# Causal decayed attention regrouped by 128 tokens of both sequences, in a fused attention and expert layer

**Trace summary.** One profiled execution on the slowest core, in us unless ns is written; L12 is line 12 of the kernel. 1 busy time (PEld: TensorE's weight loads), 2 busy tenths in 40 slices (PEclk: granted clock), 3 DMA queues, 4 the chain that ended last, 5 costly groups with the idle time before them and its releaser, 6 DMA issues.

```text
span 65.2 us, 1195 instructions; the slowest of 8 cores (63.3 to 65.2 us)
## 1 busy us (share of the span) xinstructions
PE 51.1 (78%) x332; PEld 43.1 (66%) x332; DVE 41.7 (64%) x122; ACT 38.6 (59%) x131; POOL 38.2 (59%) x62
## 2 busy tenths in 40 slices
PE   0070399775999990599999999999999999999700
PEld 0030389420568340389989999998999999999600
DVE  0040049997999999998999893688382024265250
ACT  5311002538996158556749689995565866959620
POOL 6505000679999997199760032699538977897000
PEclk9999999999999999955899999999999999999999
DMA  0736989993000000000000000000000000000202
GB/s 0 220 92 140 304 286 326 305 338 95 1 0 0 0 0 0 0 5 0 5 10 0 0 0 0 0 0 0 5 0 10 0 0 0 0 0 10 80 1 80
DMA packets 2214, 3.77 MB, mean 58 GB/s; under 512 B 512, under 2 KB 1536, under 8 KB 2208
## 3 DMA queue, kind: packets, MB, share of 16 engines
q1 hardware_dynamic: 2208, 3.70, 18.4%
HBM read 3.43 MB, written 0.26 MB: 57 GB/s over the span
## 4 chain that ended last, share of the span: by engine, by line
PE 52%; DVE 20%; DMA 11%; issue 5%; ACT 3%; SPq 3%; POOL 2%; DVEq 0%; ACTq 0%; POOLq 0%
DMA rot<-in_rotation 11%; PE bank_a L565 6%; PE bank_s L565 5%; PE bank_c L421 5%; PE bank_s L472 4%; DVE qs L794 3%; PE bank_u L497 3%; PE bank_u L499 3%; PE bank_u L498 3%; PE bank_c L552 3%; SPq L391 3%; DVE dp L808 2%; DVE qk L774 2%; POOL ln_r L982 2%; PE bank_g L497 2%
## 5 line engine op out<-in xcount | busy, mean ns | idle before, releaser
L724 POOL TENSOR_TENSOR kv<-qk,v 128x512 f32<-128x512 f32 x6 | 6.7, 1143 | 5.9 <-ACT v L601 5.8
L457 PE MATMUL bank_s<-kv,mask 128*128 128x512 f32 x16 | 8.5, 637 | 1.7 <-POOL kv L724 1.3
L700 ACT ACTIVATE cbc<-bank_c 128x256 f32<-128x256 f32 x16 | 6.1, 383 | 4.0 <-PE bank_c L552 3.9
L945 DVE TENSOR_TENSOR hid<-bank_u,part 128x256 f32<-128x256 f32 x8 | 3.4, 425 | 7.1 <-PE bank_a L565 4.1
L1068 POOL TENSOR_TENSOR part<-sil,cbc 128x256 f32<-128x256 f32 x8 | 5.8, 731 | 1.1 <-ACT cbc L700 1.1
L1068 POOL TENSOR_TENSOR hid<-part,cbc 128x256 f32<-128x256 f32 x8 | 5.8, 734 | 0.8 <-ACT cbc L700 0.6
L457 PEld LDWEIGHTS bank_s<-kv,mask 128*128 128x128 f32 x16 | 2.5, 192 | 5.6 <-POOL kv L724 2.4
L565 PE MATMUL bank_a<-d_centred,hid 128*128 128x128 f32 x36 | 6.2, 274 | 0.0
L497 PE MATMUL bank_u<-xm_hi,w_up 128*128 128x256 f32 x18 | 5.8, 323 | 0.0
L552 PE MATMUL bank_c<-comb_t,sel 128*128 128x256 f32 x16 | 5.3, 330 | 0.0
L565 PE MATMUL bank_s<-d_centred,hid 128*128 128x128 f32 x36 | 5.3, 274 | 0.0
(11 more groups left out here) (173 smaller groups left out, 163.6 us busy)
## 6 DMA issues: line engine op xcount, KB each, us to landing
d_in<-in_downs SPq DMA_DIRECT2D x1, 640.0 KB, 7.9
g_in<-in_gates SPq DMA_DIRECT2D x1, 584.0 KB, 9.8
u_in<-in_ups SPq DMA_DIRECT2D x1, 576.0 KB, 11.0
rot<-in_rotation SPq DMA_DIRECT2D x1, 512.0 KB, 7.0
x<-in_x SPq DMA_DIRECT2D x2, 128.0 KB, 3.0
x<-in_x SPq DMA_DIRECT2D x1, 256.0 KB, 6.6
result<-x SPq DMA_DIRECT2D x2, 128.0 KB, 1.8
w_in<-in_qk SPq DMA_DIRECT2D x1, 192.0 KB, 2.6
```

Source lines behind the costliest of these rows:

```text
L457: m = mm(bank_state[h][:, :], before, kv[b][r][h][:, :], start=(r == 0), stop=(r == R - 1))
L700: activate(cbc[j][:, :], bank_c[:, 0:N], Copy).then_inc(sems["cbc_done"], 1)
L724: return engine.tensor_tensor(kv[b][r][h][:, :].rearrange("p (h u v) -> p h u v", u=DH, v=DH), k.unsqueeze(3).broadcast_to([P, HH, DH, DH] ...
L945: tt(dst[:, :], bank_up[(b * UNITS + n) % 2][:, 0:N], other[:, :], ALU.mult).then_inc(up_used(b, n)[0], 1)
```

**Starting point.**

| | us |
|---|---|
| median of 3 runs (lowest, highest) | 67.06 (67.02, 67.65) |
| profiled execution, its own time | 66.96 |
| its span, core 6, the slowest | 65.2 |
| busy: PE, DVE, ACT, POOL | 51.1, 41.7, 38.6, 38.2 |
| load of rotation, 512 KB: issued, on its way | 2.59, 7.02 |
| last stretch 61.0 to 65.2: PE, DVE, ACT busy | 0.58, 1.03, 1.25 |

**Task.**

```python
# x: (16, 256, 128); H = 16 heads of 8 channels; scale[h] = 1 - 2**(-5-h)
def attn(x):
    Q, K, V = (einsum('bsd,hud->bshu', x, W) for W in (WQ, WK, WV))
    Q, K = xpos_rotate(Q), xpos_rotate(K)
    QKD = einsum('bihd,bjhd->bhij', Q, K) * decay(scale)      # scale**(i-j) where i >= j, else 0
    return group_norm(einsum('bhij,bjhd->bihd', QKD, V), gamma, beta, H) @ WO
def ffn(x):   # 16 experts of 64, the best two by router score, and a shared one of 128
    combine = softmax_of_top2(x @ router_w.T + router_bias)
    hidden = silu(x @ gate_k) * (x @ up_k)                    # for each expert k
    return sum_k(combine_k * (hidden @ down_k)) + shared(x)
x = x + layernorm(attn(layernorm(x)))
x = x + layernorm(ffn(layernorm(x)))
```

**Modification.** A group is now 128 tokens of both sequences: group 0 the first half of each, group 1 the second; `r` is the sequence. The triangle includes the diagonal, so there are no near terms; group 1 adds the whole sum of group 0's `kv` through a matmul with ones (`carry`). `kv` is laid out with the summed index innermost, and all four sums run on VectorE. Keys are rotated before queries, group 1's keys on GpSimd. Keys and queries stay unscaled by the first norm; v is scaled by 1/(variance + eps), and the eps of the head norm is multiplied by the same token's variance. The means of WO and the down weights are taken out by matmuls with the centring matrix. Loads are split and reordered (w with wv in it, x0, rotation of group 0's keys, of its queries, masks, x1, rotation of group 1, then the expert weights). The order of the stages changes with it.

```diff
-        prefix.1.1.1 project_out.0.0 project_out.0.1 reduce_pe.1.0 warm.1 warm.1 ... (20 warm.1 in all)
+        carry.0.0 prefix.1.0.0 carry.0.1 prefix.1.0.1 turn_ret.0.0 turn_ret.0.1 carry.1.0 project_out.0.0 project_out.0.1
+        prefix.1.1.0 carry.1.1 prefix.1.1.1 warm.1 warm.1 warm.1 warm.1 turn_xm.0.0 turn_xm.0.1 warm.1 warm.1
+        warm.1 route.0 gate.0.0
+        gate.0.1 gate.0.2 gate.0.3 up.0.0 gate.0.4 up.0.1 gate.0.5 up.0.2 turn_comb.0
...
+        x_shift.0 outer_dve.0.0.1 rotate.0.1 rotate_sum.0.1 x_stats.1 x_aggr.1 apply.0.0 x_recip.1 reduce.0.0
+        apply.0.1 head_var.0.0 reduce.0.1 head_recip.0.0 scale_heads.0.0 head_var.0.1 head_recip.0.1 scale_heads.0.1
+        rotate.1.1 rotate_sum.1.1 x_eps.1 x_shift.1 y_recip.0.0 first_residual.0.0 y_recip.0.1 first_residual.0.1
...
+        norm_x1.0.1 xm_high_dve.0.0 xm_low.0.0 xm_high_dve.0.1 xm_low.0.1 apply.1.0 logits.0
+        best.0 best_index.0 score_gap.0 index_float.0 one_hot.0 apply.1.1 reduce.1.0 hidden.0.0 hidden.0.1
+        reduce.1.1 hidden.0.2 head_var.1.0 head_var.1.1 head_rstd.1.0 hidden.0.3 head_rstd.1.1
+        head_rstd.1.2 head_rstd.1.3 hidden.0.4 head_rstd.1.4 head_rstd.1.5
+        head_rstd.1.6 hidden.0.5 head_rstd.1.7 head_rstd.1.8 scale_heads.1.0
+        scale_heads.1.1 hidden.0.6 hidden.0.7 hidden.0.8
...
-                m = mm(bank_state[h][:, :], before, kv[b][r][h][:, :], start=(r == 0), stop=(r == R - 1))
+                m = mm(state[r][:, half(h)], upto_now, kv[b][r][h][:, :], start=(b == 0), stop=True)
...
+            def carry(r, h):
+                pe.wait_ge(sems["pads_ready"], 1)
+                pe.wait_ge(sems["qs_done"], r + 1)
+                mm(state[r][:, half(h)], ones[:, :], kv[0][r][h][:, :], start=True, stop=False)
+            def centre_rows(i):
...
+                for k in range(first, last):
+                    m = mm(bank_m[:, tile(k - first)], d_in[:, tile(k)], centre, start=True, stop=True)
...
+                tt(qs[r][:, :].rearrange("p (h v u) -> p h v u", v=DH, u=DH),
+                   state[r][:, :].rearrange("p (h v u) -> p h v u", v=DH, u=DH),
+                   heads(qk[b][QUERIES][:, r, :]).unsqueeze(2).broadcast_to([P, H, DH, DH]), ALU.mult
+                   ).then_inc(sems["qs_done"], 1)
...
-                                        qs[b][h][:, :, :].rearrange("p r (n u v) -> p (r n) v u", u=DH, v=DH),
+                nc.vector.tensor_reduce(result(b, r), qs[r][:, :].rearrange("p (n u) -> p n u", u=DH), AX, ALU.add
+                                        ).then_inc(sems["ret_done"], 1)
...
             def up(b, n):
                 if m == 0:
-                    pe.wait_ge(*qk_read(0))
+                    pe.wait_ge(sems["qs_done"], R + 1)
                 if m >= 2:
                     pe.wait_ge(*up_used((m - 2) // UNITS, (m - 2) % UNITS))
```

More of the change, by code:

```diff
@@ L27 @@
 P = 128
-R = S // P
-N = S
+B = S // P
+R = SEQS
+N = R * P
 UNITS = E * F // P + 1
@@ L63, in constants @@
     s = np.zeros((S, 2, H, DH))
-    for n, w in enumerate((grow, 1.0 / grow)):
+    for n, w in enumerate((1.0 / grow, grow)):
         c[:, n, :, 0::2] = cos[:, None, :] * w[:, :, None]
@@ L68, in constants @@
         s[:, n, :, 1::2] = sin[:, None, :] * w[:, :, None]
-    c = c.reshape(P, R * 2 * D)
-    s = s.reshape(P, R * 2 * D)
-    before = np.triu(np.ones((P, P)), 1)
+    rotation = np.stack([c.reshape(S, 2, D), s.reshape(S, 2, D)], axis=2)
+    rotation = rotation.reshape(B, P, 4 * D).transpose(1, 0, 2).reshape(P, B * 4 * D).astype(np.float32)
+    upto = np.triu(np.ones((P, P)))
     count = np.broadcast_to(np.arange(E), (P, E))
-    rotation = np.concatenate([c, s], axis=1).astype(np.float32)
-    masks = np.concatenate([before, count], axis=1).astype(np.float32)
-    ident = np.eye(P, dtype=np.float32)
+    masks = np.concatenate([upto, np.eye(P), count], axis=1).astype(np.float32)
     centre = (np.eye(D) - 1.0 / D).astype(np.float32)
@@ L84, in constants @@
                 sel[row, (row % E) // 2, m] = 1.0
-    return rotation, masks, ident, centre, sel.reshape(2 * E, PAIRS * P)
+    return rotation, masks, centre, sel.reshape(2 * E, PAIRS * P)
 STAGES = dict(
     pe="""
[L91 to L101, removed]
@@ new lines @@
+        up.0.3 up.0.4 spread.0.0 gate.0.6 down.0.0.0 up.0.5 up.0.6 spread.0.1
+        down.0.0.1 gate.0.7 gate.0.8 up.0.7 spread.0.2 up.0.8 down.0.1.0 spread.0.3 turn_ret.1.0 turn_ret.1.1
+        down.0.1.1 down.0.2.1 down.0.2.0 down.0.3.1 project_out.1.0 project_out.1.1 spread.0.4 down.0.3.0 spread.0.5
+        down.0.4.1 spread.0.6 down.0.4.0 down.0.5.0 turn_xm.1.0 turn_xm.1.1 spread.0.7 down.0.5.1 down.0.6.1
+        route.1 gate.1.0 up.1.0 gate.1.1 up.1.1 gate.1.2 gate.1.3 turn_comb.1
+        up.1.2 spread.1.0 gate.1.4 gate.1.5 down.0.6.0 spread.1.1 down.0.7.1 gate.1.6
@@ L150, in run, with build @@
         stages[stage](*(int(n) for n in which))
-def build(nc, qk_w, wv_w, ident_in, x_in, rotation, masks, gates, ups, downs, affine, router_bias, sel_in, out):
+def build(nc, w_qkv, x_in, rotation, masks, gates, ups, downs, affine, router_bias, sel_in, out):
     fp32 = mybir.dt.float32
@@ L169, in pb @@
             return ctx.enter_context(nc.psum_tensor(name, [P, 512], fp32))
[L172 to L178, removed]
+        w_in = sb("w_in", [P, 4 * D])
+        wqk_in, wv_in, centre = w_in[:, 0:2 * D], w_in[:, 2 * D:3 * D], w_in[:, 3 * D:]
+        rot = sb("rot", [P, B, 2, 2, D])
+        mask = sb("mask", [P, 2 * P + E])
+        upto_now, ident, count = mask[:, 0:P], mask[:, P:2 * P], mask[:, 2 * P:]
+        ones = sb("ones", [P, P])
         g_in = sb("g_in", [P, E + UNITS * P])
@@ L204, in build @@
         x_mv = each("x_mv", B, [P, R, 2])
+        ln1_v = each("ln1_v", B, [P, R])
+        ln1_r = each("ln1_r", B, [P, R])
         ln1_e = each("ln1_e", B, [P, R])
-        ln1_r = each("ln1_r", B, [P, R])
         shift = each("shift", B, [P, R])
         v = each("v", B, [P, R, D])
[L209 to L212, removed]
+        k_in = sb("k_in", [P, R, D])
+        k_a = sb("k_a", [P, R, D])
+        rot_b = [each(f"rot_b{b}_", 2, [P, R, D]) for b in range(B)]
+        qk = [each(f"qk{b}_", 2, [P, R, D]) for b in range(B)]
         kv = [[each(f"kv{b}_{r}_", HALVES, [P, KV]) for r in range(R)] for b in range(B)]
[L214 to L222, removed]
+        qs = each("qs", R, [P, H * DH * DH])
+        ret_sb = sb("ret_sb", [P, R, D])
+        gn_sq = each("gn_sq", B, [P, R, D])
+        gn_v, gn_y, gn_h, gn_g, gn_s = (each(n, B, [P, R * H]) for n in ("gn_v", "gn_y", "gn_h", "gn_g", "gn_s"))
         ret_n = each("ret_n", B, [P, R, D])
@@ L261, in build @@
         x2 = each("x2", B, [P, R, D])
[L264 to L271, removed]
+        state = [ctx.enter_context(nc.psum_tensor(f"state{r}", [P, 1024], fp32)) for r in range(R)]
+        bank_k, bank_q, bank_v, bank_m = (pb(n) for n in ("bank_k", "bank_q", "bank_v", "bank_m"))
+        bank_up = (state[0][:, 0:512], state[0][:, 512:])
+        bank_c, bank_o = state[1][:, 0:512], state[1][:, 512:]
+        bank_gate = (bank_q, bank_k)
+        bank_qk = (bank_k, bank_q)
+        bank_values = (bank_v, bank_k)
+        bank_turn = ((bank_v, bank_m), (bank_m, bank_m))
+        bank_out = ((bank_o, bank_o), (bank_v, bank_m))
         PER = dict(
-            x_st=1, x_mv=1, x_eps=1, x_rstd=1, shift_done=1, qk_ps=R, v_ps=R, v_sb=R,
-            pre_ps=HALVES, qs_done=HALVES, dp_done=1, dots_done=1, near_ab=1, near_done=1,
-            retf_done=HALVES, sq_done=HALVES, gnv_done=HALVES, gnr_done=1, retn_done=R, rett_ps=R, rett_sb=R,
+            x_st=1, x_mv=1, x_var=1, x_recip=1, eps_done=1, shift_done=1, k_ps=1, q_ps=1, v_ps=1, v_sb=R,
+            pre_ps=R, qs_done=R, q_ab=1, q_done=1,
+            ret_done=R, sq_done=R, gnv_done=R, root_done=R, gnr_done=R, retn_done=R, rett_ps=R, rett_sb=R,
             wo_ps=R, y_var=R, x1_done=R, ln2_var=R, xm_done=R, xmt_ps=R,
@@ L344, in high_part, with rotated, result @@
             return sems["high_dve" if here else "high_act"], R * sum(HIGH_ON_DVE[i] == here for i in range(b)) + r + 1
-        def rotated(b, r):
-            same = sum(WHOLE[i] == WHOLE[b] for i in range(b))
-            return (sems["qk_whole"], same + 1) if WHOLE[b] else (sems["qk_done"], R * same + r + 1)
-        def qk_read(b):
-            same = sum(WHOLE[i] == WHOLE[b] for i in range(b))
-            return sems["qk_sb" if WHOLE[b] else "rot_ab"], R * (same + 1)
+        def rotated(b, n):
+            return (sems["q_done"], b + 1) if n == QUERIES else (sems[f"k{b}_done"], 1)
+        def result(b, r):
+            return (bank_v[:, 2 * P:3 * P], bank_k[:, 0:P])[r] if b == 0 else ret_sb[:, r, :]
         def tile(t):
@@ L391, in load @@
                 sp.dma_start(dst, src).then_inc(sems[f"ld_{name}"], 16)
-            load("qk", w_in[:, :], qk_w)
-            load("x0", x[0][:, 0:R, :], x_in[0, :, 0:R, :])
-            load("xt0", x[0][:, R:, :], x_in[0, :, R:, :])
```

(157 more changed lines are left out.)

310 lines of the change are left out of this document (109 added, 201 removed).

**Predicted.** Two waits of TensorE, for group 0's and group 1's normed rows, were taken to set the time, with no gap from 47.5 to 60.9 us; 67.06 - 0.2 - 1.1 - 0.8, rounded to 65.0 us, range 62.6 to 67.3.

**After the run.** The edit cost 12.3% of the run time.

| us | before | after |
|---|---|---|
| median (lowest, highest) | 67.14 (67.02, 67.65; 5 runs) | 75.12 (74.64, 77.89; 5 runs) |
| ratio of the times, 95% interval | | 1.123 [1.116, 1.131] |
| span of the profiled execution, slowest core | 65.2 | 73.3 |
| busy: PE, DVE, ACT, POOL | 51.1, 41.7, 38.6, 38.2 | 56.0, 38.3, 34.3, 33.8 |

The 77.89 is an execution in which the cores of one die had a lower granted clock (0.81 to 0.83) than the others (0.95), and the ratio leaves it out.

The account below looks back on a forecast made before the run.

Parts of the forecast that it names:

- Group 0's attention: 9 us earlier forecast: Group 0's heads scaled near 19 us instead of 26.9, first gate product 8 us later, about 27, 9 us earlier.
- The keys' rotation: Start of group 0's attention: a small first rotation load replaces one landing at 9.6 us; rotation near 8 us.
- the contiguous sum: VectorE's sum over contiguous elements: about 1.2 us in place of the strided 2.02.
- About 11 us from the first gate product to group 1's heads: VectorE's query products, sums and nine norm steps between hidden units: heads scaled near 38 us again, counted from 27.
- From the heads to group 1's first gate product 9.2 us, so near 47.3: Group 1's way from scaled heads to first gate product: 9.2 us as before, so again near 47.3.
- Fewer down products are left, so the last stretch is 1 us shorter: After group 1's first gate product: about 5 fewer of group 0's down products, 0.22 us each; 1.1 in the sum.
- a faster chain: Small further gain beside the fewer down products, called "little more"; 0.8 us in the sum.
- The way to slower that was named: Group 1's VectorE chain, locked by GpSimd's copies, 3 us longer; expert units near 50, end 68.5; slower by over 1%: 0.11.

**Why the prediction was wrong.**

Predicted were 65.0 us (62.6 to 67.3) and a faster kernel; measured were 75.12 and a ratio of 1.123. The forecast put group 1's first gate product near 47.3 us, and it came at 54.1. Three steps failed. Of the 6.8 us by which it came later, 4.7 are group 0's first gate product (31.7 for 27) and 2.1 the way from group 1's scaled heads (11.3 for 9.2); the last stretch adds 3.4 (1.5 us longer, for 1.1 and 0.8 shorter). Apart from two slow prefix sums, what they share is that the prediction priced VectorE's work, but neither the places of group 1's sums and turn in TensorE's list nor what its gaps cost.

**The cause of the slowdown.** The new order of the engines' lists lets TensorE run out of work before group 1's rows are ready. It moves group 1's last sums and head norm further into group 0's expert work on VectorE, and on TensorE the turn of group 1's heads behind all nine gate and all nine up products of group 0 (before, behind four and two). From that turn to group 1's first gate product a chain through ScalarE, TensorE, GpSimd and VectorE (turn, projection, variance, two powers, residual, norm, turn, split) takes 10.1 us, 8.8 before. Before, it ran beside group 0's products and TensorE was busy for all of it; now 6.5 us of work are left for TensorE in those 10.1, and 9.35 in the 12.3 before them. The two groups' first gate products lie 22.4 us apart instead of 11.0. It is shown in both directions: with the change's computation kept and the lists of all engines put in the order of before (VectorE's from group 1's first query product on, the others' from group 0's routing on), the kernel took 67.54 us, with the old computation in the new order 82.21, where the kernel before took 66.68.

**Group 0's attention: 9 us earlier forecast, 4.7 measured.** The keys' rotation (8.7 us for "near 8") and the contiguous sum (1.21 for 1.2) were right. The heads were scaled at 21.7 for 19: the query product waited for the first two prefix sums until 13.3, while VectorE stood idle for 2.1 us. These two took 3.75 us, the next two 1.88 for the same matmuls; the granted clock is given as 1.00 in both stretches, so the reason stays open, but at the later pace they would have ended up to 1.9 us earlier (an estimate from these two rows). The first gate product then came 10.0 us later, not 8. The prediction priced that way on VectorE, where a sum had gone, and overlooked TensorE: eight matmuls of 0.86 us (four prefixes and four with ones) wait there for GpSimd's outer products, which begin at 20.7 us. Group 0's heads, ready at 21.7, are turned behind four of them at 24.5, and the turn of its normed rows stands behind all eight, which run to 28.6. With group 0's first turn and projection put ahead of them the projection came 3.2 us earlier and the first gate product only 0.7, since the turn of the normed rows was still behind the last prefix, and the time did not move beyond the noise (74.73 for 75.12).

**"About 11 us from the first gate product to group 1's heads": right.** 31.7 to 42.8 us; TensorE waited 2.8 us for its up banks in it, where some 2 were forecast. With 3.7 us of VectorE's work there left out, the heads were scaled 2.3 us earlier and the kernel took 73.47: the work counts only in part.

**"From the heads to group 1's first gate product 9.2 us, so near 47.3": failed, it was 11.3 us and 54.1.** The 9.2 were read where TensorE turned the heads 0.1 us after they were scaled and took 8.8 from there. Here its turn comes 1.2 us after, and the way is 10.1 us. About 0.6 of the 1.3 us more are the clock: kept full, by matmuls on zeros in the gaps, it left a way of 9.5. That the TensorE list alone would hold the turn was not looked at in the diff: with VectorE's order put back alone the heads were scaled at 37.2 us, TensorE turned them at 45.9, and the kernel took 77.18. The Trainium skill's page "TensorE: Matmul & The Clock Gate" says in its opening table that this engine's queue pulls weight loads ahead of matmuls in flight. In the trace of this run the matmuls kept the list's order: the turn, ready, waited 8.7 us behind products.

**"Fewer down products are left, so the last stretch is 1 us shorter": wrong, 1.5 us longer.** It took 15.7 us instead of 14.2. Five of group 0's 18 down products were left for it instead of ten, as counted; but the saving left out the clock and the idle time. After the gaps the granted clock fell to half (1.2 of 2.4 GHz), and the matmuls of the gate and up products followed each other every 0.21 us instead of 0.12 until about 58.1 us. The page "TensorE: Matmul & The Clock Gate" of the Trainium skill names the same two rates in its Part 1. With 11 matmuls on zeros in the gaps the clock stayed full and the kernel took 73.12; but even then the stretch took 14.7 us, 1.1 of them idle time of TensorE for group 1's routing weights, which before the change was filled. The 0.8 us for "a faster chain" had no source, and the chain was slower. The clock is a quarter of the loss, and a consequence of the gaps.

**The chances.** The way to slower that was named (GpSimd's copies lock VectorE, group 1's chain there takes 3 us longer, its units begin at 50 us, 68.5 us in all) had the right place, but not the cause or the size: VectorE took the 11 us forecast for it, and the units began at 54.1. It got 0.11 with all slower outcomes. The lateness was counted on VectorE alone; the idle time of TensorE after it, and the clock after that, were not.

**Open.** TensorE's order alone, with VectorE's left as changed, is in no run: its heads are ready only at 42.8 us, so little could come of it; that is argued, not shown. Apart from VectorE's list alone, only all lists together were exchanged, so how the loss divides among them is open. What the new grouping costs or gives with a schedule of its own is open too; with the old order of the later stages it stood at 67.54 against 66.68.

**What to carry to other kernels.**

When a kernel alternates two groups on fixed lists, read for the second group how long its chain of small operations is, and what TensorE has left to do while it runs; a chain of 9 to 10 us must be started while at least as much independent TensorE work is still ahead. A diff of the lists must be read on every engine: the latest of them holds the chain, and putting back one of them can even make it slower. An earlier start of the first group is worth nothing by itself when the second one does not come earlier with it: in the old order the new computation began group 0's gate products 1.2 us earlier than before and group 1's at 47.5 us as before, and was no faster.

**What the runs showed of the hardware.**

- The granted clock fell to half although TensorE was far from idle: 6.47 of 10.1 us busy between 44.0 and 54.1 us, its longest wait there 1.71 us, and half rate from about 51.5 us on. With 11 matmuls on zeros more in the gaps it stayed full. In the two runs where TensorE stood still for 3.0 and 3.1 us before group 0's routing (VectorE's list in the old order, alone or with all others), half rate was granted within 0.7 us of its starting again.
- Two prefix sums of the changed kernel took 3.75 us from 9.55 us on and two more 1.88 from 14.42 on, with a granted clock of 1.00 in both stretches. No run shows why.
- VectorE's shortest operations can take as long as GpSimd's: an operation on 2 elements a partition took 1.06 us while one of GpSimd's outer products of 1.07 us ran, and its like 0.15 when begun as that product ended. The Trainium skill, "GPSIMD Engine Reference", section "Specifications", names interfaces to the state buffer (SBUF) that the two share, and contention with some of VectorE's instructions there; the trace agrees. Timeline of VectorE, changed kernel:

```profile
22.77 1.06 DVE L742 TENSOR_SCALAR ln_e<-ln_v 128x2 f32<-128x2 f32 x1
23.74 0.15 DVE L728 TENSOR_SCALAR shift<-x_mv 128x2 f32<-128x2 f32 x1
```
